# A cross-attention block: the setup and the first pair reordered, and the gathered q and k rows interleaved with the mask rows

### What is the reference?

```python
xq = layer_norm(x, qn_w, qn_b)
ctx = layer_norm(context, cn_w, cn_b)
q = (xq @ q_w).reshape(B, N, H, D)
kv = (ctx @ kv_w).reshape(B, M, 2, H, D)
k, v = (kv[:, :, 0], kv[:, :, 1])
attn = jnp.einsum('bnhd,bmhd->bhnm', q, k) * scale
attn = jnp.where(xa_mask[:, None, :, :], neg, attn)
attn = jax.nn.softmax(attn, axis=-1)
out = jnp.einsum('bhnm,bmhd->bnhd', attn, v).reshape(B, N, C)
x = x + out @ proj_w + proj_b
h = layer_norm(x, n2_w, n2_b)
h = jax.nn.gelu(h @ fc1_w + fc1_b, approximate=False) @ fc2_w + fc2_b
return x + h
```

### What does the change do?

Three parts. (1) In `QR`, `KR`, `QM` and `KM` the gathered rows stand on partitions 0, 1 and 2 of every seven, and the mask rows on the four between them and behind; the mask comes from the host in that layout with 125 rows. The mask is now written over all 125 rows first, and the gathers, which write over some of them, wait for it. In the loop the mask for the maxima is written by POOL instead of ACT, and the gather of q for the scores waits for the mask for the scores. (2) For pair 0 the shift doesn't go to DRAM: each score product is followed by a second product of 17 rows, `pick` by `first_shift`, into the same bank. The maxima, shifts and scores of pair 0 go by batches, and the second batch's maxima come between the first scores. (3) The setup is reordered: q ahead of k, a semaphore for each weight, the small vectors in one transfer, POOL writes pair 0's mask for the scores, and parts of the fc1 weight are split later.

```diff
+    STEP = 7
+    TAKEN = STEP * D
+    KEYS = (STEP - 3) * D
...
+            pick = before_g.enter_context(nc.sbuf_tensor("pick", [H + 1, H, MX], F32R))
...
+        FIRST_RB = (A[2], A[3], F[1])
+        FIRST_VP = A[0]
+        FIRST_SHT = F[0]
...
             for a in range(3):
-                eng.dma_start(for_max[a * D:(a + 1) * D, a:H - 1:3], per_head[:, a:H - 1:3]).then_inc(qr_loaded, 16)
-            eng.dma_start(for_max[2 * D:, H - 1:H], per_head[:, H - 1:H]).then_inc(qr_loaded, 16)
-
-        def gather_k_for_scores(eng, j):
+                eng.dma_start(for_max[a:TAKEN:STEP, a:H - 1:3], per_head[:, a:H - 1:3]).then_inc(loaded, 16)
+            eng.dma_start(for_max[2:TAKEN:STEP, H - 1:H], per_head[:, H - 1:H]).then_inc(loaded, 16)
...
+            def gather_q_for_maxima(j, cols, loaded):
+                sp.wait_ge(q_hi_stored, Q_STORES * (j + 1))
+                sp.wait_ge(mask_max, j + 1)
+                rows = qd[0, 0:(H - 1) * D, cols].rearrange("(g a d) n -> a d g n", a=3, d=D)
+                for a in range(3):
+                    sp.dma_start(QR[a:TAKEN:STEP, 0:RG - 1, cols].bitcast(F32), rows[a]).then_inc(loaded, 16)
+                sp.dma_start(QR[2:TAKEN:STEP, RG - 1, cols].bitcast(F32), qd[0, (H - 1) * D:, cols]).then_inc(loaded, 16)
+
+            def gather_q_for_scores(j, cols, loaded, first_half=None):
...
                 sp.wait_ge(s_mm, PB * j)
+                sp.wait_ge(q_hi_stored, Q_STORES * (j + 1))
+                sp.wait_ge(q_lo_stored, Q_STORES * (j + 1))
+                sp.wait_ge(mask_qk, MASK_PARTS * (j + 1) if first_half is None else MASK_PARTS // 2)
                 for a, part in enumerate((0, 1, 0)):
-                    sp.dma_start(QM[M + a:SHIFT:3].bitcast(F32),
-                                 qd[part].rearrange("(h d) n -> d h n", d=D)).then_inc(qm_loaded, 16)
+                    sp.dma_start(QM[a:TAKEN:STEP, :, cols].bitcast(F32),
+                                 qd[part, :, cols].rearrange("(h d) n -> d h n", d=D)).then_inc(loaded, 16)
...
-            for dst, src in ((raw_kv, kv_w), (raw_q, q_w)):
-                sp.dma_start(dst[:], src.rearrange("(k p) n -> p k n", p=P)).then_inc(qkv_loaded, 16)
             load_mask(0)
-            for dst, src in ((raw_w1, fc1_w), (raw_w2, fc2_w)):
-                sp.dma_start(dst[:], src.rearrange("(k p) n -> p k n", p=P)).then_inc(mlp_loaded, 16)
-            for qq in range(2):
-                for i in range(4):
-                    rows = slice(32 * i + 16 * qq, 32 * i + 16 * qq + 16)
-                    sp.dma_start(raw_p[rows], proj_w.rearrange("(q g i d) c -> q i d g c", q=2, g=G, i=4)[qq, i]).then_inc(pw_loaded, 16)
+            sp.dma_start(raw_w1[:], fc1_w.rearrange("(k p) n -> p k n", p=P)).then_inc(fc1_w_loaded, 16)
+            sp.dma_start(raw_w2[:], fc2_w.rearrange("(k p) n -> p k n", p=P)).then_inc(fc2_w_loaded, 16)
+            sp.dma_start(raw_p[:], proj_w).then_inc(pw_loaded, 16)
+            load_xa(1)
             load_ctx(1)
-            load_xa(1)
-            store_k(0)
-            store_q(0, 0)
-            store_q(0, 1)
-            gather_q_for_maxima(0)
-            gather_k_for_scores(sp, 0)
-            gather_q_for_scores(0)
+            store_q_high(0, 0)
+            store_q_high(0, 1)
+            gather_q_for_maxima(0, slice(0, N), first_loaded)
+            store_q_low(0, 0)
+            store_q_low(0, 1)
+            gather_k_for_maxima(sp, 0, first_loaded)
+            gather_q_for_scores(0, slice(0, N), first_qm_loaded, True)
+            gather_q_for_maxima(0, slice(N, TN), qr_loaded)
+            gather_q_for_scores(0, slice(N, TN), qm_loaded)
             load_mask(1)
             load_xin(0, 0)
...
-                    gather_k_for_maxima(sp, j + 1)
+                    gather_k_for_maxima(sp, j + 1, qr_loaded)
                     store_q(j + 1, 1)
-                    gather_q_for_maxima(j + 1)
-                    gather_k_for_scores(sp, j + 1)
-                    gather_q_for_scores(j + 1)
+                    sp.wait_ge(q_lo_stored, Q_STORES * (j + 2))
+                    gather_q_for_maxima(j + 1, slice(0, TN), qr_loaded)
+                    gather_k_for_scores(sp, j + 1, qm_loaded)
                 if mlp:
                     store(j - 1, 1 - par, 0)
+                if prep:
+                    gather_q_for_scores(j + 1, slice(0, TN), qm_loaded)
...
+            def pick_rows():
+
+                pool.memset(pick[:].bitcast(F32), 0.0).then_inc(pick_done, 1)
+                pool.wait_ge(pick_done, 1)
+                pool.affine_select(out=pick[:, :, 0:M], in_=pick[:, :, 0:M].bitcast(F32),
+                                   compare_op=ALU.not_equal, fill=1.0, base=0,
+                                   pattern=[[-1, H], [0, M]], channel_multiplier=1).then_inc(pick_done, 1)
+                pool.affine_select(out=pick[:, :, M:MX], in_=pick[:, :, M:MX].bitcast(F32),
+                                   compare_op=ALU.not_equal, fill=-BIG, base=-H,
+                                   pattern=[[0, H], [0, 1]], channel_multiplier=1).then_inc(pick_done, 1)
+
+            def first_mask_for_scores(b):
+                pool.wait_ge(mask_loaded, 16)
+                toks = slice(b * N, (b + 1) * N)
+                for n in range(2):
+                    heads = slice(n * (H // 2), (n + 1) * (H // 2))
+                    pool.tensor_copy(QM[0:SHIFT, heads, toks], mask_u8[:, b].unsqueeze(1).to_broadcast([SHIFT, H // 2, N])).then_inc(mask_qk, 1)
...
+            def mask_for_maxima():
+
+                pool.tensor_copy(QR[:], mask_u8[:].rearrange("p b n -> p (b n)").unsqueeze(1).to_broadcast([RROWS, RG, TN])).then_inc(mask_max, 1)
...
             rstd_x(0)
+            first_mask_for_scores(0)
+            first_mask_for_scores(1)
+            pick_rows()
             rstd_x(1)
             for n in range(4, 8):
                 fc2_weight_low(n)
             pool.wait_ge(rows_loaded, 2 * 16)
 
             def body(j, par, mlp, prep, ahead):
+                if prep:
+                    pool.wait_ge(mask_loaded, 16 * (j + 2))
+                    pool.wait_ge(r_mm, RBANKS * (j + 1))
                 add_proj_b(j, par)
+                if prep:
+                    mask_for_maxima()
                 low_o(j, 0)
...
+            def first_shift_rows(b):
+                if b == 0:
+                    act.wait_ge(first_shift_mm, 1)
+                else:
+                    act.wait_ge(shiftT_mm, 1)
+                act.activation(first_shift[:, b * N:(b + 1) * N], FIRST_SHT[0:H + 1, b * N:(b + 1) * N],
+                               ACT.Copy).then_inc(first_shift_done, 1)
+
+            act.dma_start(vec_rows[:], vectors).then_inc(vecs_loaded, 16)
+            act.dma_start(raw_kv[:], kv_w.rearrange("(k p) n -> p k n", p=P)).then_inc(kv_w_loaded, 16)
+            act.wait_ge(consts, 12)
+            act.activation(warm[:], eps[:, 0:1], ACT.Exp)
             act.activation(KM[:].rearrange("p h b m -> p (h b) m"), pat_m[0:SROWS].to_broadcast([SROWS, H * NB, MX]),
                            ACT.Copy).then_inc(pat_done, 1)
+            act.activation(KR[:].rearrange("p h b m -> p (h b) m"), pat_r[0:RROWS].to_broadcast([RROWS, H * NB, MX]),
+                           ACT.Copy).then_inc(pat_done, 1)
+            act.wait_ge(vecs_done, 2)
+            weight_high(qw_hi, raw_q, q_w_loaded, 0, q_w_hi_done)
+            weight_high(kvw_hi, raw_kv, kv_w_loaded, 2, kv_w_hi_done)
             mask_for_maxima(0)
-            act.wait_ge(setup_done, 2 + 1)
+            for k in (1, 0):
+                act.wait_ge(xT_mm, KC - k)
+                act.activation(xT_hi[:, k], XT[k][:], ACT.Copy).then_inc(xT_hi_done, 1)
+            mlp_weight_high(0)
+            act.wait_ge(c_sum_done, 1)
+            act.activation(cT_hi[:], cT_cols, ACT.Copy).then_inc(cT_hi_done, 1)
+            load_rows()
+            act.wait_ge(q_bias_done, 1)
+            q_high(0, 0)
+            mlp_weight_high(1)
+            q_high(0, 1)
+            act.wait_ge(kv_bias_done, 1)
             k_high(0)
-            q_high(0, 0)
-            q_high(0, 1)
-            act.wait_ge(pat_done, 2)
-            gather_k_for_maxima(act, 0)
+            act.wait_ge(k_hi_done, G)
+            store_k_part(act, 0, k_hi, k_hi_stored)
             proj_weight_high()
-            for n in range(8):
+            act.wait_ge(k_lo_done, G)
+            store_k_part(act, 1, k_lo, k_lo_stored)
+            mlp_weight_high(2)
+            mlp_weight_high(3)
+            act.wait_ge(pat_done, 1)
+            gather_k_for_scores(act, 0, first_qm_loaded)
+            for n in range(4, 8):
                 mlp_weight_high(n)
-            mask_for_scores(0)
-            shift_rows(0)
-            spread_shift(act, 0)
+            first_shift_rows(0)
...
                 for p in range(PB):
                     exp(j, p)
-                    if prep and p == 3:
+                    if not mlp and p == 3:
```

(266 more changed lines are left out.)

283 lines of the change are left out of this document (144 added, 139 removed).

### What did one profiled run look like?

How to read it: one execution, slowest core, us unless ns; L and a number is a source line. 1 busy time by engine, 2 the same in 40 slices (tenths; PEclk the granted TensorE clock), 3 DMA queues, 4 the chain that set the end, 5 groups by cost and what they waited for, 6 DMA issues and landing times.

```text
span 793.9 us, 17013 instructions
## 1 busy us (share of the span) xinstructions
PE 758.0 (95%) x5615; PEld 638.2 (80%) x5615; DVE 602.3 (76%) x1379; ACT 562.2 (71%) x781; POOL 181.2 (23%) x185
## 2 busy tenths in 40 slices
PE   6748899999999999999999999999999999999998
PEld 6636779788787978888797978879797887879687
DVE  5737787888787878878887878878778887868453
ACT  4608677887777777786777778677777778777732
POOL 3312214130321314031131412122141303112130
PEclk9759899999999999999999999999999999999999
DMA  7766749485675939476594948667493957749100
GB/s 243 152 101 156 87 142 137 128 139 125 148 107 159 141 116 142 112 153 115 150 124 139 132 114 154 111 154 111 149 148 116 140 120 147 108 122 134 32 28 26
DMA packets 89479, 100.47 MB, mean 127 GB/s; under 512 B 9061, under 2 KB 63577, under 8 KB 89433
## 3 DMA queue, kind: packets, MB, share of 16 engines
q1 hardware_dynamic: 88694, 99.55, 64.8%
q10 hardware_dynamic: 754, 0.53, 0.3%
HBM read 69.22 MB, written 30.83 MB: 126 GB/s over the span
## 4 chain that ended last, share of the span: by engine, by line
PE 46%; issue 22%; DVE 12%; DMA 10%; POOL 3%; ACT 3%; SPq 2%; POOLq 0%; DVEq 0%; ACTq 0%
PE A L865 13%; PE F L865 10%; PE A L944 4%; PE ST L935 4%; DMA xin<-in_x 4%; DVE shift L665 3%; DMA sd<-cT_lo 3%; PE ST L917 2%; PE A L960 2%; PE F L989 2%; DVE o_tok L713 2%; PE F L991 2%; PE F L990 2%; DMA QR<-qd 1%; DVE xT_hi L637 1%
## 5 line engine op out<-in xcount | busy, mean ns | idle before, releaser
L507 ACT ACTIVATE probs<-ST 78x512 f32<-78x512 f32 x256 | 137.5, 587 | 61.4 <-PE ST L935 59.1
L989 PE MATMUL F<-w_hi,g_hi 128*128 128x256 f32 x480 | 138.5, 288 | 0.0
L991 PE MATMUL F<-w_hi,g_lo 128*128 128x256 f32 x480 | 133.8, 279 | 0.0
L990 PE MATMUL F<-w_lo,g_hi 128*128 128x256 f32 x480 | 133.8, 279 | 0.0
L527 ACT ACTIVATE QM<-mask_u 77x2048 fp32r<-77x2048 uint8 x64 | 116.9, 1897 | 0.0
L593 DVE TENSOR_TENSOR g_lo<-g_f,g_hi 128x512 fp32r<-128x512 f32 x128 | 88.3, 690 | 32.8 <-ACT g_hi L541 30.0
L424 POOL TENSOR_TENSOR xin<-xin,projb 128x1024 f32<-128x1024 f32 x16 | 38.1, 2384 | 319.8 <-DVE g_lo L593 288.8
L935 PE MATMUL ST<-QM,KM 127*78 127x256 f32 x512 | 94.1, 295 | 3.9 <-ACT probs L507 2.0
L989 PEld LDWEIGHTS F<-w_hi,g_hi 128*128 128x128 f32 x480 | 90.3, 188 | 6.2 <-issue 6.2
L990 PEld LDWEIGHTS F<-w_lo,g_hi 128*128 128x128 f32 x480 | 90.5, 189 | 0.0
L935 PEld LDWEIGHTS ST<-QM,KM 127*78 127x78 f32 x512 | 58.6, 146 | 39.3 <-ACT probs L507 27.0
(11 more groups left out here) (168 smaller groups left out, 1864.5 us busy)
## 6 DMA issues: line engine op xcount, KB each, us to landing
QM<-qd SPq DMA_DIRECT2D x48, 512.0 KB, 14.4
xa<-in_x SPq DMA_DIRECT2D x16, 512.0 KB, 4.0
qd<-q_hi SPq DMA_DIRECT2D x32, 256.0 KB, 2.1
qd<-q_lo SPq DMA_DIRECT2D x32, 256.0 KB, 2.0
xin<-in_x SPq DMA_DIRECT2D x16, 512.0 KB, 5.1
QR<-qd SPq DMA_DIRECT2D x16, 480.0 KB, 5.2
out<-xin SPq DMA_DIRECT2D x30, 256.0 KB, 6.8
KM<-kd SPq DMA_DIRECT2D x48, 156.0 KB, 6.9
```

The source lines that it names most:

```text
L507: act.activation(probs[:, quad % NSLOT, 2 * (p % 2):2 * (p % 2) + 2], ST[p % 2][0:MX].rearrange("p (h n) -> p h n", n=N), ACT.Exp, scale=S ...
L989: pe.matmul(dst, g_hi[:, k, tok], w2_hi[:, k], start=(k == 0), stop=False)
L990: pe.matmul(dst, g_hi[:, k, tok], w2_lo[:, k], start=False, stop=False)
L991: last = pe.matmul(dst, g_lo[:, k, tok], w2_hi[:, k], start=False, stop=(k == HC - 1))
```

### How long did it take before?

| what | value |
|---|---|
| measured, median of 3 runs | 793.02 us (792.24 to 795.12) |
| the profiled execution, own time / span | 795.71 us / 793.9 us |
| PE, DVE, ACT, POOL busy | 95%, 76%, 71%, 23% of the span |
| PE busy, 0 to 20, 20 to 40, 40 to 60 us | 13.49, 15.11, 8.45 us |
| granted clock in the same three stretches | 1.00, 0.77, 0.55 of full |
| PE busy, 60 to 80, 80 to 100 us (granted clock) | 17.66 us (1.00), 17.69 us (0.83) |
| PE busy, 300 to 600 us (granted clock) | 298.42 us (1.00) |
| one gather for the scores, `QM<-qd`, issue to landing | 14.4 us, median of 48 |
| POOL, `V<-V` select, 78x1024 | 1.0 us |
| ACT, the mask for the maxima at 439.44 us, `QR<-mask_u` 77x3072 | 2.76 us |
| ACT, one exp of a score bank, 78x512 | mean 587 ns, x256 |
| PE, a score product of 256 columns (`ST<-QM,KM`) | mean 295 ns, x512 |

### Did it help?

The kernel now needs 3.3% more time.

The changed kernel takes 819.67 us (median of 4 runs, 818.0 to 820.7) against 794.07 us of the kernel before beside it. The ratio is 1.0329, with a 95% interval of 1.0305 to 1.0354. The profiled execution took 820.7 us, its span is 818.9 us.

The account below looks back on a forecast made before the run. The prediction took PE to bound the loop, with gains only ahead of it: about 12 us for the round trip and 3 to 5 for the bias, against products and a later projection; net 12 less, 781 us, 80% range 769 to 797.

Parts of the forecast that it names:

- the sum: Whole kernel: gains ahead of the loop less the costs against them, net 12 us less, giving 781 us.
- the 32 short second products: Scores of pair 0: at 295 ns each they cost at most 9 us, most of it hidden under exp.
- four mask copies of 4096 elements: Setup: POOL's new work, at about 1 ns an element, ends near 30 us and fits.
- The round trip of the shift: Ahead of pair 0's scores: the shift's way through DRAM falls away, winning about 12 us.
- The two small terms: Ahead of the loop: 3 to 5 us won at the fc1 bias wait, 3 to 5 us lost by pair 1's later projection.
- the wait of 4.9 us for the fc1 bias: Setup, behind the weight splits: moving half the splits and reordering the second batch's maxima wins 3 to 5 us of it.
- a later k and q projection of pair 1: First body: it can lengthen pair 1's wait for the gathered rows, costing 3 to 5 us.
- The loop: From 300 to 600 us: bound by PE at full clock; ACT loses 2.8 us a pair, POOL gains it, neither binds.
- The strongest way to the other side: Loop: q's later gather or the shift's rows land 2 us late in 14 pairs, losing 28 us: about 809; slower overall 0.13.

### Why was the prediction wrong?

I forecast 781 us and it is 819.67. Two costs that the sum did not hold, about 20 us by the second products and about 10 us by GpSimd's early mask copies, outweigh what the change wins. These are the steps, as they were forecast and as they came.

**The main cause: the second products cost PE its clock.** The prediction priced the 32 short second products at their duration, at most 9 us, mostly hidden under exp, and its sum of 12 us gave them nothing. That step failed: they cost about 20 us, through the clock and through the time between products. In the changed kernel the 32 products of 17 rows alternate with the 32 score products of 125 rows, and from 60 to 100 us PE is busy for 38.4 of 40 us at a granted clock of 0.54 of full, nearly all of it at the lower level, 1.2 of 2.4 GHz. With 125 rows in the same 32 products, padded with zeros, and nothing else of the arithmetic changed, the kernel took 797.94 us: 21.7 us of the loss hang on the row count. With the products left out it took 792.35 us. Timeline of PE in the changed kernel (start, us, engine, what):

```profile
75.83 0.49 PE L1122 MATMUL ST<-first_shift,pick 17*78 17x256 f32 x1
76.26 0.50 PE L1121 MATMUL ST<-QM,KM 125*78 125x256 f32 x1
76.69 0.49 PE L1122 MATMUL ST<-first_shift,pick 17*78 17x256 f32 x1
```

The cost has two parts. The alternation itself spaces products of 256 columns 0.27 us apart at full clock instead of 0.12; my estimate for 64 products is 64 x 0.15 = 10 us, at most, since some of it can pass while PE would wait anyway. The four products whose results one exp reads then take 1.08 us, more than the 0.59 us of the exp that was to hide them, where four of 125 rows take 0.48. And the clock falls while PE counts as busy, so that the other products of the body slow down too (512 columns take 0.63 us instead of 0.40), and the alternation takes 0.43 us each. Both parts show in the length of the first body, from its first scores to the second body: 77.2 us in the changed kernel, 59.7 us in the one profile with 17 rows whose clock was mostly up (0.88 from 50 to 90 us), and 49.6 us with 125 rows on the same schedule, at 1.00. By the Trainium skill, TensorEngine Tiling (Array Packing), section Key Properties, changing the tiling mode of the array drains TensorE. The 0.27 against 0.12 us fits a drain at each change of row count, but no run here shows which mode a product ran in.

Not all of the 21.7 us need be the products' own: 3.3 us of it lie ahead of the first scores (48.1 instead of 51.4 us), where the maxima ran at 0.82 instead of 0.50. Two kernels in which VectorE's stalls were taken away and eight dense products stood ahead of the scores, and which differ in the row count alone, took 804.84 and 785.31 us: that gives 19.5 us.

**It is not a missing warm-up, and not only a wait.** Eight dense products ahead of the first scores brought 816.04 us: the clock was 1.00 in 50 to 57 us and 0.54 in 60 to 100. There it fell in a wait of 3.3 us. With 125 rows in the second products and no dense products ahead it fell in a wait of 3.4 us as well, to 0.50 from 58 to 66 us, but was back at 1.00 from 68 us on. With VectorE's stalls taken away and the dense products ahead, the 17-row form took 804.84 us. In its profiled execution the clock fell to 0.51 at 60 us after 16 us of nearly unbroken work, and it came back at 64 us; that execution, at 796.04 us, was the fastest of five, and how the clock ran in the other four, at 802 to 805 us, is known by its mean alone (0.966 to 0.968 of full, against 0.987). The same schedule with 125 rows took 785.31 us, and its clock stayed at 1.00 from 40 to 100 us.

**GpSimd's work fits in its own time, but not in VectorE's.** I counted four mask copies of 4096 elements that end near 30 us, and called them fitting. They have 2048 elements each and end at 19.9 us, and that was the wrong question. Each copy holds up one of VectorE's operations from SBUF to SBUF: x of pair 0 was normalised in 7.65 us instead of 1.37. Behind it ctx took 2.80 us instead of 0.73, beside GpSimd's fill and selection of `pick`. With the copies started after that, the kernel took 809.61 us, 10.1 us less. There a VectorE operation with both inputs in SBUF took 2.04 us instead of 0.73 beside the copies, while two with one input in PSUM (`xT_lo`) took 1.29 us, against 1.27 without them. The same shows in the first body, where two small shift operations (`L884`, `L886`) take 1.61 and 2.67 us beside GpSimd's addition and its mask copy, and 0.17 and 0.18 us where those wait. VectorE, then GpSimd, in the changed kernel:

```profile
57.27 1.61 DVE L884 TENSOR_SCALAR shift<-shift 128x2 f32<-128x2 f32 x1
58.91 2.67 DVE L886 TENSOR_SCALAR shift<-shift 128x32 f32<-128x32 f32 x1
```

```profile
56.50 2.35 POOL L505 TENSOR_TENSOR xin<-xin,projb 128x1024 f32<-128x1024 f32 x1 [13.80 <-PE F L1074]
58.80 2.74 POOL L500 CAST QR<-mask_u 125x3072 fp32r<-125x3072 uint8 x1
```

The Trainium skill's SBUF — State Buffer, section SBUF: two separate sides, has a GpSimd operation share one pair of ports with a VectorE operation that runs in a 2-port mode, or that has two inputs in SBUF while GpSimd reads there, under an exclusive lock held for the whole instruction. By that rule, the trace agrees: the four operations span 7.65 us, the four copies 7.58. No run here shows which mode VectorE's operations ran in.

**The round trip of the shift does fall away, by about the size forecast.** PE's wait of 9.2 us and the eight products of 3.75 us are gone. The first scores come at 51.39 instead of 58.16 us, 6.8 us earlier, although the start lost 8 us to the stall; with that removed (and 125 rows in the second products, eight dense products ahead) they come at 43.6 us, 14.5 earlier. Of this that kernel, the fastest measured, keeps 8.3 us at the end, against the 12 that I gave the whole change.

**The two small terms.** I counted 3 to 5 us won from the wait of 4.9 us for the fc1 bias ahead of the maxima. The wait went, but PE then waited 4.7 us at the same place for the gathered k, so that next to nothing was won there. Against it I put 3 to 5 us for a later k and q projection of pair 1, by a longer wait for the gathered rows. That wait did not come: in the first body PE waited 1.5 us for gathered rows before, and not at all in the changed kernel and in the fastest one. The first body of the fastest kernel still takes 49.6 us instead of 45.4, so 4.2 us more, and what makes it longer was not separated.

**The loop came out as forecast, but not for the reason given.** The strongest way to the other side that I named was a gather of q that lands too late behind ACT's mask in each pair, with 809 us. That is near the measured time by luck, since the loop lost nothing. I had given it 14.4 us to landing and 4 us to spare. It was issued 18.9 us ahead of the scores instead of 28.6, and it lands in 6.5 us. From the second body on both kernels take 690.3 us. That the rows on every seventh partition made the landing short is only argued: layout, later issue and the store ahead of it changed together, and no run told them apart.

**What stays open.** Whether the small number of rows itself holds the clock down, or the empty time that the alternation makes between the products, was not separated: a run of 17-row products only, without the alternation, would tell. The second stall, of VectorE's small shift operations beside GpSimd's work in the first body, was never taken away alone. The accounts close to within a few us. Taken away one at a time, the 17 rows gave back 21.7 us and GpSimd's early copies 10.1; with both gone, the second stall too, and the dense products put back, it was 34.4 us (819.67 less 785.31). Of these, 25.6 are the measured loss, and the rest is the gain that the loss had hidden.

### What carries over to other kernels?

A small extra product is not priced by its duration: ask what it does to its neighbours. If it has far fewer rows than the products that it alternates with, try padding it to theirs; in this kernel the zeros were worth 19.5 to 21.7 us. And before work is given to an idle GpSimd, look at what VectorE does in the same microseconds, since in this kernel copies of 1.9 us each held up operations that take 0.40 us alone.

### What did the runs show of the hardware that was not expected?

- The granted clock can stay at its lower level through nearly all of 40 us in which PE counts as busy: 38.37 of 40 us busy, clock 0.54, from 60 to 100 us of the changed kernel. A busy share near 100% is no evidence of full speed.
- From 60 to 100 us of the changed kernel the clock came up once, behind six dense products of the projection of q: 0.92 and 0.93 in 82 to 86 us. It was 0.50 again in 86 to 88, with PE busy throughout and eight alternating products ahead of the fall.
- Products of 17 and 125 rows in turn start 0.27 us apart at full clock; products of 125 rows on the same columns start 0.12 us apart.
- One DMA gather of 512 KB landed in 6.5 us instead of 14.4 (medians of 45 and 48), and the queue's share of 16 engines' time fell from 64.8% to 42.8% for nearly the same bytes (99.55 and 97.74 MB).
